# A graph network on one core: transposes in seven pieces, exponential products on GpSimd, and row carries added by one-hot products of TensorE

## The diff under test

Three things are done. (1) The transposing DMA of a block, one of 6272 rows, becomes seven of 896 rows, issued at the steps 4 to 10 of the block's 16 in place of all at step 4; each capping step waits for its own piece. (2) The products of the messages with the exponentials move from VectorE to GpSimd, which runs them as the loads land; VectorE only scans. (3) The sums that enter the rows are no longer stored and gathered 49 times: GpSimd writes a list of node numbers, VectorE compares it with the first node of each row, and TensorE multiplies the resulting one-hot matrix with `into` (49 products of 125 x 128 by 125 x 65, float32) into PSUM, from where VectorE adds it in seven parts.

```diff
@@ GpSimd
+            gp.wait_ge(exp_done, 2)
+            for u in range(RING):
+                gp.wait_ge(msg_out[u], BOTH * ITERS)
+            gp.iota(node_of[:, :], [[1, PADDED]], base=0, channel_multiplier=0, ...).then_inc(node_listed, 1)
+            with gp.Fori(0, RUNS // RING) as i:
+                for u in range(RING):
+                    gp.wait_ge(seg_in[u], BOTH * (i + 1))
+                    gp.tensor_tensor(seg[:, u, :, :], seg[:, u, :, :],
+                                     exp_w[:, bass.ds((RING * i + u) * RUN, RUN)].unsqueeze(2).to_broadcast([ROWS, RUN, MSGW]), ALU.mult).then_inc(weighed, 1)
             for u in range(RING):
                 gp.wait_ge(seg_out[u], BOTH * (RUNS // RING))
-            gp.wait_ge(into_out, 16)
             for b in range(BLOCKS):
                 gp.indirect_dma_start(agg[:, b, :], None, sums, ...).then_inc(ends_in, 16)
-                gp.indirect_dma_start(agg_in[:, b, :], None, row_sums, ...).then_inc(ends_in, 16)
@@ VectorE
+            step(v.tensor_copy(row_first[:, :], dst_f[:, 0:1]))
+            step(v.tensor_tensor(ends_here[:, :], dst_f[:, 0:1], next_f[:, :], ALU.not_equal))
...
+            v.wait_ge(node_listed, 1)
+            step(v.tensor_scalar(node_of[:, :], node_of[:, :], row_first[:, 0:1], None, ALU.is_equal))
-            def weigh(i, u):
...
-            weigh(0, 0)
             for u in range(RING):
-                weigh((u + 1) // RING, (u + 1) % RING)
                 run_sums(0, u, first=(u == 0))
-            with v.Fori(1, RUNS // RING - 1) as i:
+            with v.Fori(1, RUNS // RING) as i:
                 for u in range(RING):
-                    weigh(i + (u + 1) // RING, (u + 1) % RING)
                     run_sums(i, u)
...
-            step(v.tensor_scalar(into[:, :], ps[0:ROWS, 2, 0:MSGW], keep_on[:, 0:1], None, ALU.mult))
+            step(v.tensor_scalar(into[:, :], ps[0:ROWS, 2, 0:MSGW], keep_on[:, 0:1], ends_here[:, 0:1], ALU.mult, ALU.mult))
...
-            v.wait_ge(ends_in, 32 * BLOCKS)
-            step(v.tensor_tensor(agg_in[:, :, :], agg_in[:, :, :], over(spans[:, :], MSGW), ALU.mult))
-            step(v.tensor_tensor(agg[:, :, :], agg[:, :, :], agg_in[:, :, :], ALU.add))
+            v.wait_ge(ends_in, 16 * BLOCKS)
+            v.wait_ge(into_pe, 1)
+            for q in range(GRP):
+                step(v.tensor_tensor(agg[:, GRP * q:GRP * (q + 1), :], agg[:, GRP * q:GRP * (q + 1), :],
+                                     ps[:, q, 0:GRP * MSGW].rearrange("p (b c) -> p b c", c=MSGW), ALU.add))
@@ ScalarE, after(j, b, ...), step j of a block
-                    sc.dma_start(turned, turning, transpose=True).then_inc(to.turned_in, 16)
+                if TURN_AT <= j < TURN_AT + PIECES:
+                    rows = slice((j - TURN_AT) * PIECE, (j - TURN_AT + 1) * PIECE)
+                    sc.dma_start(turned[:, rows], turning[rows, :], transpose=True).then_inc(to.turned_in[j - TURN_AT], 16)
...
                 if j >= CAP_AT:
+                    sc.wait_ge(to.turned_in[j - CAP_AT], (b + 1) * 16)
                     if j == CAP_AT:
-                        sc.wait_ge(to.turned_in, (b + 1) * 16)
                         sc.wait_ge(to.c_out, (b + 1) * 16)
...
-            sc.wait_ge(line_v, 7)
-            sc.dma_start(row_sums, into[:, :]).then_inc(into_out, 16)
@@ TensorE
+            pe.wait_ge(line_v, 7)
+            for b in range(BLOCKS):
+                m = pe.matmul(ps[:, b // GRP, b % GRP * MSGW:(b % GRP + 1) * MSGW], node_of[:, b * LANES:(b + 1) * LANES], into[:, :], start=True, stop=True)
+            m.then_inc(into_pe, 1)
```

More of the change, by code:

```diff
@@ L56 @@
 GRP = 7
+PIECES = 7
+PIECE = PADDED // PIECES
 SLOTS8, SLOTS16 = 6, 3
@@ L66, in gnn_kernel @@
     sums = nc.dram_tensor("running_sums", [EDGES, MSGW], F32, kind="Internal").ap()
-    row_sums = nc.dram_tensor("sums_into_rows", [ROWS, MSGW], F32, kind="Internal").ap()
     dst_list = nc.dram_tensor("dst_as_float", [EDGES // SUB, SUB], F32, kind="Internal").ap()
@@ L126, in gnn_kernel @@
         last_i = sb("last_i", [LANES, BLOCKS], I32)
-        spans = sb("spans", [LANES, BLOCKS], F32)
+        ends_here = sb("ends_here", [ROWS, 1], F32)
+        row_first = sb("row_first", [ROWS, 1], F32)
         gidx = sb("gidx", [ROWS, RING, TILES], I32)
@@ L193, in gnn_kernel @@
         into = sb("into", [ROWS, MSGW], F32)
+        node_of = sb("node_of", [ROWS, PADDED], F32)
         ph.close()
@@ L206, in gnn_kernel @@
         agg = sb("agg", [LANES, BLOCKS, MSGW], F32)
-        agg_in = sb("agg_in", [LANES, BLOCKS, MSGW], F32)
         den = sb("den", [LANES, BLOCKS], F32)
@@ L254, in gnn_kernel @@
         seg_out = [sem(f"seg_out{u}") for u in range(RING)]
-        weighed, scanned, into_out, ends_in = (
-            sem("weighed"), sem("scanned"), sem("into_out"), sem("ends_in"))
+        weighed, scanned, node_listed, into_pe, ends_in = (
+            sem("weighed"), sem("scanned"), sem("node_listed"), sem("into_pe"), sem("ends_in"))
         nt_ready, nt_t, nt_copied, nt_mm, nt_out = (
@@ L260, in __init__ @@
             def __init__(self, name):
-                self.marked, self.met, self.free, self.caught_out, self.turned_in, self.t_ready, self.t_out, self.c_ready, self.c_out, self.begun, self.caught = (
-                    sem(f"{name}_{what}") for what in ("marked", "met", "free", "caught_out", "turned_in", "t_ready", "t_out", "c_ready", "c_out", "begun", "caught"))
+                self.turned_in = [sem(f"{name}_turned_in{k}") for k in range(PIECES)]
+                self.marked, self.met, self.free, self.caught_out, self.t_ready, self.t_out, self.c_ready, self.c_out, self.begun, self.caught = (
+                    sem(f"{name}_{what}") for what in ("marked", "met", "free", "caught_out", "t_ready", "t_out", "c_ready", "c_out", "begun", "caught"))
         count, recount = Count("count"), Count("recount")
@@ L278, in gnn_kernel @@
         WIDE = 2 * DIM + 1
-        PIECES = 7
-        PIECE = PADDED // PIECES
         CAP_AT, TURN_AT = 9, 4
@@ L470, in _ @@
             gather(GROUPS // RING - 1, last=True)
+            gp.wait_ge(exp_done, 2)
+            for u in range(RING):
+                gp.wait_ge(msg_out[u], BOTH * ITERS)
+            gp.iota(node_of[:, :], [[1, PADDED]], base=0, channel_multiplier=0, allow_small_or_imprecise_dtypes=True).then_inc(node_listed, 1)
+            gp.wait_ge(exp_done, 2)
+            with gp.Fori(0, RUNS // RING) as i:
[3 more added lines that the diff above has]
+                                     exp_w[:, bass.ds((RING * i + u) * RUN, RUN)].unsqueeze(2).to_broadcast([ROWS, RUN, MSGW]), ALU.mult).then_inc(weighed, 1)
             for u in range(RING):
                 gp.wait_ge(seg_out[u], BOTH * (RUNS // RING))
-            gp.wait_ge(into_out, 16)
             for b in range(BLOCKS):
@@ L478, in _ @@
                                       bounds_check=last_edge, oob_is_err=False).then_inc(ends_in, 16)
-                gp.indirect_dma_start(agg_in[:, b, :], None, row_sums, bass.IndirectOffsetOnAxis(ap=row_i[:, b:b + 1], axis=0),
-                                      bounds_check=last_row, oob_is_err=False).then_inc(ends_in, 16)
         @block.vector
@@ L601, in _ @@
             number(found, steps, SUB)
-            step(v.tensor_tensor(spans[:, :], steps[:, :, 0], node_no[:, :], ALU.is_equal))
             index(sub_i, SUBS, row_f[:, :])
@@ L819, in product_out @@
                 v.wait_ge(nt_out, 13 * (k + 1))
-            v.wait_ge(ends_in, 32 * BLOCKS)
-            step(v.tensor_tensor(agg_in[:, :, :], agg_in[:, :, :], over(spans[:, :], MSGW), ALU.mult))
-            settled()
-            step(v.tensor_tensor(agg[:, :, :], agg[:, :, :], agg_in[:, :, :], ALU.add))
+            v.wait_ge(ends_in, 16 * BLOCKS)
[3 more added lines that the diff above has]
+                                     ps[:, q, 0:GRP * MSGW].rearrange("p (b c) -> p b c", c=MSGW), ALU.add))
             settled()
@@ L1051, in after @@
                     sc.nop().then_inc(to.begun, 1)
-                    sc.dma_start(turned, turning, transpose=True).then_inc(to.turned_in, 16)
-                if raw and j == CAP_AT:
-                    sc.wait_ge(to.turned_in, (b + 1) * 16)
+                if TURN_AT <= j < TURN_AT + PIECES:
+                    rows = slice((j - TURN_AT) * PIECE, (j - TURN_AT + 1) * PIECE)
+                    sc.dma_start(turned[:, rows], turning[rows, :], transpose=True).then_inc(to.turned_in[j - TURN_AT], 16)
+                if raw and j == TURN_AT + PIECES:
+                    for k in range(PIECES):
+                        sc.wait_ge(to.turned_in[k], (b + 1) * 16)
                     sc.dma_start(counts[bass.ds(b, 1), :, 0, :].rearrange("a p c -> (a p) c"), turned).then_inc(to.c_out, 16)
@@ L1071, in after @@
                 if j >= CAP_AT:
+                    sc.wait_ge(to.turned_in[j - CAP_AT], (b + 1) * 16)
                     if j == CAP_AT:
-                        sc.wait_ge(to.turned_in, (b + 1) * 16)
```

(2 more changed lines are left out.)

## The program it belongs to

```python
# layer 0: attention over the incoming edges of each node
se  = concat([h[src], eh]);  msg = leaky_relu(se @ W_msg)
att = sum((concat([qrh, qeh]) @ W_q / 8) * (se @ W_k))
e   = exp(att - segment_max(att, dst)[dst])
agg = segment_sum(e / segment_sum(e, dst)[dst] * msg, dst)
hn  = layernorm(leaky_relu(agg @ W_out) + h) * gamma + beta
# layers 1 to 3: sums over neighbours, normalised by degree
# (3 hops, then 1 hop, then a mean from source to target and one from target to source)
x = layernorm(x + layer(x, ...))
```

## Baseline

| | |
|---|---|
| time, median of 3 | 4923.23 us (4921.45 to 4960.19) |
| the profiled execution | 4937.84 us, span 4936.0 us |
| TensorE busy | 3590.1 us (73%), mean granted clock 0.604 |
| GpSimd busy | 2367.8 us (48%) |
| VectorE busy | 2225.8 us (45%) |
| ScalarE busy | 1434.2 us (29%) |
| DMA | 908.34 MB, 959184 packets, mean 184 GB/s |

### One profiled run, no edit

How to read it: one execution, slowest core, us unless ns; L and a number is a source line. 1 busy time by engine, 2 the same in 40 slices (tenths; PEclk the granted TensorE clock), 3 DMA queues, 4 the chain that set the end, 5 groups by cost and what they waited for, 6 DMA issues and landing times. The chain is left out here.

```text
span 4936.0 us, 75751 instructions
## 1 busy us (share of the span) xinstructions
PE 3590.1 (73%) x24417; PEld 2866.2 (58%) x24418; DVE 2225.8 (45%) x4426; ACT 1434.2 (29%) x2398; POOL 2367.8 (48%) x2029
## 2 busy tenths in 40 slices
PE   2299899899899888888887886830000039999998
PEld 2177667677666666666655664620000029999998
DVE  7345344444444444434343433359997062133204
ACT  0001233344455554555555554530000000000000
POOL 4788777777777666667666665610000700000000
PEclk9755555555555555555555555555555559999999
DMA  4144787987888877887877778766775218788885
GB/s 120 44 116 122 130 172 177 174 189 193 180 193 208 183 192 179 201 186 200 196 171 192 192 193 159 191 173 179 213 216 164 24 40 289 262 292 293 292 285 190
DMA packets 959184, 908.34 MB, mean 184 GB/s; under 512 B 745526, under 2 KB 832598, under 8 KB 953970
## 3 DMA queue, kind: packets, MB, share of 16 engines
q1 hardware_dynamic: 151339, 504.40, 33.0%
q10 hardware_dynamic: 672222, 288.90, 27.4%
q0 software_dynamic: 135472, 112.82, 10.9%
HBM read 558.46 MB, written 267.02 MB: 167 GB/s over the span
## 5 line engine op out<-in xcount | busy, mean ns | idle before, releaser
L446 POOL DMA_INDIRECT rows_mem<-node_projections,gidx x1600 | 2049.6, 1281 | 485.2 <-issue 479.5
L1247 PE MATMUL ps<-w_edge,feats 64*125 64x128 f32 x3200 | 1258.2, 495 | 76.2 <-DVE rows_mem L659 73.3
L1248 PE MATMUL ps<-wq,feats 128*125 128x64 f32 x3200 | 1088.2, 442 | 0.0
L1248 PEld LDWEIGHTS ps<-wq,feats 128*125 128x125 f32 x3200 | 788.8, 308 | 361.8 <-issue 361.7
L1247 PEld LDWEIGHTS ps<-w_edge,feats 64*125 64x125 f32 x3200 | 784.7, 304 | 339.2 <-issue 168.7
L656 DVE TENSOR_TENSOR rows_mem<-ps,rows_mem 125x256 f32<-125x256 f32 x400 | 169.9, 425 | 1669.4 <-PE ps L1248 1475.6
L1267 PE MATMUL ps<-count_mem 128*128 128x196 f16 x3136 | 606.1, 366 | 335.1 <-ACT ps L1038 311.6
L1033 ACT ACTIVATE count_mem<-ps,sixteen 128x392 f16<-128x392 f32 x784 | 452.1, 577 | 1299.9 <-PE ps L1267 958.1
L1267 PEld LDWEIGHTS ps<-count_mem 128*128 128x128 f16 x3136 | 457.4, 150 | 414.5 <-issue 376.5
L1065 ACT ACTIVATE count_mem<-count_mem,sixteen 128x896 fp8e4<-128x896 f16 x343 | 354.3, 1034 | 457.4 <-issue 456.7
L1324 PE MATMUL ps<-mem_a,ring 128*128 128x128 f16 (+1 forms) x7203 | 411.2, 220 | 67.0 <-DVE mem_a L872 67.0
(11 more groups left out here) (223 smaller groups left out, 2241.2 us busy)
## 6 DMA issues: line engine op xcount, KB each, us to landing
ring<-capped_counts SPq DMA_DIRECT2D x245, 784.0 KB, 4.5
feats<-in_edge_q SPq DMA_DIRECT2D x200, 500.0 KB, 5.4
counts_to_turn<-count_mem ACTq DMA_DIRECT2D x49, 1568.0 KB, 14.7
feats<-in_edge_k SPq DMA_DIRECT2D x200, 250.0 KB
messages<-msg_mem SPq DMA_DIRECT2D x200, 227.5 KB
seg<-messages SPq DMA_DIRECT2D x20, 2275.0 KB
running_sums<-seg ACTq DMA_DIRECT2D x20, 2275.0 KB
capped_counts_turned<-count_mem ACTq DMA_DIRECT2D x49, 784.0 KB
```

Source lines behind the costliest of these rows:

```text
L446: gp.indirect_dma_start(gat[:, u, j, :], None, table, bass.IndirectOffsetOnAxis(ap=gidx[:, u, j:j + 1], axis=0), bounds_check=last_node, o ...
L1247: pe.matmul(o[:, 0:2 * DIM], kf[h * DIM:(h + 1) * DIM, u, c * ROWS:(c + 1) * ROWS], w_edge[h * DIM:(h + 1) * DIM, :], start=True, stop=True)
L1248: m = pe.matmul(o[:, 2 * DIM:3 * DIM], qf[:, u, t * ROWS:(t + 1) * ROWS], wq[:, :], start=True, stop=True)
```

## Expected

It took TensorE's waits for ScalarE, VectorE's scan period of about 24 us and the chained gathers as limits. 4923 - 100 (counting) - 70 (scans) - 64 (gathers) - 3 (passes) = 4686 us, range 4600 to 4790.

## Measured

The kernel now needs 4.4% less time.

The changed kernel takes 4717.97 us, median of 4 runs (4705.1 to 4734.1), against 4925.49 us before, median of 4: a ratio of 0.956, 95% interval 0.9519 to 0.9602. The profiled execution took 4705.1 us, span 4703.3 us. That is within the range forecast, but two of the three parts of the sum are not as forecast.

What follows compares the result with a forecast made beforehand.

Steps and rivals of the forecast that it cites:

- The counting term: Counting stage: half of TensorE's 311.6 us waiting for ScalarE comes from transpose issues, two thirds of that goes: 100 us.
- The two fractions: Counting stage: half of TensorE's 311.6 us of waits comes from transpose issues, and two thirds of that half goes.
- The scan term: Scan stage: with the product on GpSimd the period falls from about 24 to 20 us; 20 runs end 70 us sooner.
- The step that failed: Scan stage: GpSimd's product, W about 11 us, leaves VectorE only 18.02 us of scans per run.
- The other step: Scan stage: loads and stores overlap on the DMA engines and lengthen, so the period is 20 us rather than 18.
- The gather term: After the scans: 49 of 98 gathers go, 64 us; seven short adds replace one of two VectorE passes, 3 us.
- The path to slower: Counting stage: fixed issue cost near 8.99 us makes ScalarE the bound, 6400 us at worst, 5300 at 4 us; slower: 0.05.
- a slack of 900 us: Counting stage: slack of about 900 us, subtracted from 2600 us of added transpose issue in the path to slower.

## Looking back

### Why the prediction was right in the sum and wrong in two of its terms

The forecast took 100 us off in the counting stage, 70 in the scans and 67 in the gathers and passes, and came to 4686 us; measured were 4718 us. The total was near by luck: two errors of over 110 us each cancelled.

**The cause of the gain.** One transposing DMA per block made ScalarE stand still for 9.3 us (456.7 us over 49 blocks), and TensorE, which builds the counts in four banks that ScalarE must clear, waited 311.6 us for ScalarE. Seven short issues of 1.2 us in the median, one at each of seven steps, let ScalarE clear windows in between; TensorE's wait fell to 131.8 us, and the counting stage ended at 3078.4 in place of 3291.5 us. The waits of TensorE for ScalarE that overlap a standstill behind a transpose, counted one by one in the trace, sum to 171 us before and 4 us after. With one transpose put back and the rest left as changed, they sum to 179 us again and the kernel took 4928.7 us, as before the change (ratio 1.0006, 0.9988 to 1.0024). With all seven issued in a row they sum to 282 us and it took 5005.2 us. So the gain of the whole kernel is the interleaving; of the 66 us that the gathers gave, the scans took 46 back.

**The counting term: right mechanism, too small.** I had taken 100 us, half of TensorE's 311.6 us of waits as due to the transposes and two thirds of that as curable, with ScalarE's cost the same in sum. By the profiles the stage gave 213 us. The half was near, 171 us; of it nearly all went, 167 us, and not two thirds. TensorE's wait for ScalarE as a whole fell by 180 us. The rest of the 213 us is not traced to one cause: TensorE's idle time between 500 us and the end of the stage fell from 391 to 189 us, so other waits shrank too. ScalarE's issues took 556 us in place of 496, about the same as assumed, but its standstill fell from 457 to 272 us, since a short issue hides partly behind the copy in progress. The two fractions were guesses that no row carried. Half of what TensorE still waits for ScalarE, 65 of 131.8 us, overlaps the other standstill of a block, the one after the store of the counts (334 us before, 340 after); what shortening that one would give was not tried.

**The scan term: wrong sign.** I had let the product leave VectorE's 24 us period for nothing, and taken 20 us for the rest; that GpSimd's product could slow the scans was not among the rivals. But the 65 scans of a run went from 18.02 to 26.36 us: while GpSimd's product runs, one scan stands for nearly its whole length (the longest took 9004 ns; a product with no scan beside it, 8.90 us). The move took 5.58 us from VectorE in each of 20 runs and gave it 8.3 us or more back in 16 of them. The scans took 499 us in place of 357, which is 143 more for 112 saved, while VectorE's waits stayed near 30 us (31.5 us for products, 28.3 us for loads before); the stage grew from 497.6 to 544.0 us. With the product back on VectorE alone the kernel took 4664.9 us, 53 us less than the changed one, and the scans were at 18.02 us again. With the product left out altogether the scans stayed at 17.9 us a run beside 277 GB/s of transfers, so neither the new buffers nor the transfers slow them. The step that failed is that GpSimd works beside VectorE for nothing. The other step, that loads and stores overlap, lengthen and hold the period at 20 us, was not reached, as the scans held it at 26.6 us. It stays open: without a product the loads did lengthen and two late runs of scans waited 0.78 and 2.87 us for them, so with a product in the ring 18 us would hardly have been held.

The Trainium skill (SBUF — State Buffer, "SBUF: two separate sides") says that VectorE and GpSimd share a port pair by an exclusive lock held for a whole instruction, and that a VectorE operation with two SBUF inputs takes part in it only against a GpSimd operation that reads SBUF. The traces agree: the scan has two such inputs, and with a plain copy of 4.52 us on GpSimd a run took 22 us. By that rule I estimate a period of about 18 + 9 = 27 us, and 26.57 us was measured (3285.35 - 3258.78). The Trainium skill (GPSIMD Engine Reference, "Performance versus the Vector engine") puts GpSimd at 1.96 times VectorE's time, for a two-input add; here the product, with no scan beside it, took 8.90 / 5.58 = 1.6 times.

**The gather term: right.** 49 gathers at 1.30 us left the chain, and two VectorE passes of 3.48 us became seven adds of 3.86 us together; 67 us were forecast and the rest of the kernel after the scans is 66 us shorter. This is read from the profiles alone; no run put these gathers back. The one-hot products of TensorE ended before the second of the remaining gathers began and held up nothing, as forecast.

**The path to slower.** The strongest path to a slower time was a fixed cost of each transpose's issue, 4 to 9 us, which would have made ScalarE the bound. It did not come about: the 343 short issues took 556 us against 496 us of the 49 long ones, 60 us for 294 issues more, 0.2 us each by my estimate. Issued in a row they took 600 us. The forecast gave 5300 us for a fixed cost of 4 us, and that sum doesn't come out: 49 x 6 x 4 = 1176 us, less a slack of 900 us that stands in no row, is 276 us, and on top of 4686 us that makes about 4960.

### What to carry to other kernels

When an engine both issues DMAs and frees buffers for another one, look at how long one issue holds it against how much the buffers can bridge: cut a long issue into pieces and put the freeing work between them, not after them. Before moving a pass from VectorE to GpSimd, ask whether what remains on VectorE reads two SBUF operands; if so, as with the scans here, the pass is not in parallel, and it pays only if GpSimd's instruction is shorter than VectorE's was (here 8.90 against 5.58 us; it did not pay). A total that comes out right says little of the terms: cut the two traces at the same instants and compare stage by stage.

### What the hardware showed that I had not expected

Pieces of a transpose issued in a row cost more than one whole: 11.6 us of standstill per block against 9.3, and 600 us of issue in all against 496.

GpSimd is locked out as fully as VectorE is. With a copy in place of the product, a copy that takes 4.52 us took 20.45 us where it had to wait for a run of scans to end, while elsewhere it got in between them at once. In the changed kernel two of the 20 products took over 20 us as well, the second (20.51 us, begun at 3104.43 us) and the fifth. What decides which of the two happens, these runs don't show.

An instruction of VectorE with one tensor operand was held up as well. Before, VectorE's scaling of the identity took:

```profile
3294.43 0.29 DVE L731 TENSOR_SCALAR row_diag<-ident,row_keep 125x125 f32<-125x125 f32 x1
```

After, beside GpSimd's list of node numbers, which only writes:

```profile
3078.45 6.21 POOL L477 IOTA node_of<- 125x6272 f32 x1 [66.54 <-ACT mem_a L1106]
3079.31 1.81 DVE L736 TENSOR_REDUCE row_keep<-mem_c 125x1 f32<-125x1600 f32 x1
3081.16 0.15 DVE L738 TENSOR_SCALAR row_keep<-row_keep 125x1 f32<-125x1 f32 x1
3081.34 3.39 DVE L740 TENSOR_SCALAR row_diag<-ident,row_keep 125x125 f32<-125x125 f32 x1
```

It ended at 3084.73 us, when the list was done (3084.66 us), and took 3.39 us, as it did in all five other kernels with this list (3.39 us in each); the reduction ahead of it, 1.81 us as before, ran beside the list undisturbed. The Trainium skill (SBUF — State Buffer, "SBUF: two separate sides") counts VectorE's two-port modes among the users of the lock, which would fit; that this scaling ran in such a mode no run here shows.
